# All blocks of the first norm through HBM, loads asked for by ScalarE; rounded low-rank parts; last norm in smaller parts

## The diff under test

Blocks 2 and 3 take the same way as the others: normalised in place, stored, loaded back regrouped, transposed by VectorE; TensorE's transposes (`to_features`) and ScalarE's copies out of PSUM (`take_features`) go. All loads back are issued by ScalarE's queue and not by SyncE's. The low-rank part of P2, one float32 product before, is split and made of three f32r products as in the other phases; its split operand lies in the memory of accumulator zone 3. In the last block of the last norm VectorE takes three quarters of the row and ScalarE one, and the third quarter is stored by a transfer of its own. Waits on the removed semaphores become waits on `lt_low`.

```diff
@@ -45,20 +45,19 @@
 SC_STEP = [(ph, u // 4) for _, ph, u in SC_AT]
 SM_IN_AT = [(0, 1), (0, 2), (0, 3), (0, 3)] + SC_STEP[4:]
 EXP_AT = [(ph + (s + 1) // 4, (s + 1) % 4) for ph, s in SM_IN_AT]
-ROWS_AT = [(MO, 10, 3), (MO, 11, 1), (MO, 11, 2), (MO, 11, 3),
+ROWS_AT = [(MO, 10, 3), (MO, 11, 1), (MO, 11, 1), (MO, 11, 2),
            (MF, 0, 3), (MF, 0, 3), (MF, 1, 0), (MF, 1, 1)]
-LT_AT = [(MO, 12, 5), (MO, 12, 11)]
-YST_AT = [(MO, 11, 0), (MO, 11, 2), None, None,
+YST_AT = [(MO, 11, 0), (MO, 11, 2), (MO, 11, 2), (MO, 11, 3),
           (MF, 1, 0), (MF, 1, 0), (MF, 1, 1), (MF, 1, 2)]
-YLD_AT = [(MO * NPH + 11) * 4 + 3, (MO * NPH + 12) * 4 + 1, None, None] + [
+YLD_AT = [(MO * NPH + 11) * 4 + s for s in (3, 4, 5, 6)] + [
     (m * NPH + ph) * 4 + s for m, ph, s in
     ((MF, 1, 2), (MF, 1, 2), (MF, 1, 3), (MF, 2, 0))]
-TURN_AT = [(MO, 12, 2), (MO, 13, 0), None, None,
+TURN_AT = [(MO, 12, 1), (MO, 12, 3), (MO, 13, 0), (MO, 13, 1),
            (MF, 2, 0), (MF, 2, 1), (MF, 2, 2), (MF, 2, 3)]
 LRA_AT = [(MF, 0, 5), (MF, 0, 8), (MF, 0, 11), (MF, 1, 8),
           (MF, 4, 8), (MF, 4, 11), (MF, 5, 5), (MF, 5, 8)]
-PART_HI_AT = [(MF, 5, 0), (MF, 6, 1), (MF, 10, 1), (MF, 12, 1)]
-PART_LO_AT = [(MF, 5, 1), (MF, 6, 2), (MF, 10, 2), (MF, 12, 2)]
+PART_HI_AT = [(MF, 1, 0), (MF, 2, 2), (MF, 6, 1), (MF, 10, 1), (MF, 12, 1)]
+PART_LO_AT = [(MF, 1, 1), (MF, 2, 3), (MF, 6, 2), (MF, 10, 2), (MF, 12, 2)]
 GT_AT = [(MF, 2, 8), (MF, 7, 11)]
 
 V_LOADS = {0: (0,), 1: (1, 2), 2: (3,), 3: (4,), 4: (5,), 5: (6,), 6: (7,)}
...
@@ -364,22 +363,8 @@
                                   "(u t) (g d) -> (t g) u d", u=8, g=16),
                               ).then_inc(S[f"vt{b % 8 % 5}"], 16)
 
-            def load_y(n):
-
-                sync.wait_ge(S[f"yst{n}"], 16)
-                for g in range(4):
-                    r = rows(upper_lower(MO, n // 4), n % 4)[32 * g:32 * g + 32]
-                    for k in range(2):
-                        f = k * 1024 + g * 256
-                        sync.dma_start(
-                            out=r[:, :, k * 256:(k + 1) * 256],
-                            in_=d_y[n].rearrange("(a p) f -> p a f", a=4)[:, :, f:f + 256],
-                            ).then_inc(S[f"yld{n}"], 16)
-
             load_first()
             for w in range(1, NPAIR):
-                for n in at_step(YLD_AT, w - 7):
-                    load_y(n)
                 for m, ph in ((MV, 10), (MO, 0)):
                     n = w - (m * NPH + ph) * 4 - 10
                     for b in V_LOADS.get(n, ()):
...
@@ -391,8 +376,11 @@
                 sync.dma_start(out=d_out[512 + tb * 128:640 + tb * 128, 0:1024].rearrange(
                     "p (a e) -> p a e", a=2), in_=rows(zone(MF)[0], tb)[:, 0:2]
                     ).then_inc(S[f"out_l{tb}"], 16)
+            sync.wait_ge(S["fin_dve"], 5)
+            sync.dma_start(out=d_out[896:1024, 1024:1536], in_=rows(zone(MF)[0], 3)[:, 2]
+                           ).then_inc(S["out_l3"], 16)
             for tb in range(4):
-                sync.wait_ge(S[f"out_l{tb}"], 16)
+                sync.wait_ge(S[f"out_l{tb}"], 32 if tb == 3 else 16)
                 sync.wait_ge(S[f"out_r{tb}"], 16)
 
 
...
@@ -614,25 +601,13 @@
                                      start=(u % 4 == 0), stop=(u % 4 == 3))
                 inst.then_inc(S["av_mm"], 1)
 
-            def to_features(n, ib):
-
-                if n == 2:
-                    pe.wait_ge(S["eye_ld"], 16)
-                pe.wait_ge(S["ln_nrm"], n + 1)
-                for kc in range(16):
-                    inst = pe.matmul(PS[:, ib * 512 + kc * 128:ib * 512 + (kc + 1) * 128],
-                                     turned(n)[:, kc * 128:(kc + 1) * 128], I128,
-                                     is_transpose=True, start=(kc % 4 == 0), stop=(kc % 4 == 3))
-                inst.then_inc(S["lt_mm"], 1)
-
             def low_rank_in(n, b):
 
                 i, tb = n // 4, n % 4
                 if n == 0:
                     pe.wait_ge(S["eye_ld"], 16)
                     pe.wait_ge(S["la_ld"], 16)
-                    pe.wait_ge(S["lt_up"], 2)
-                    pe.wait_ge(S["lt_low"], 2)
+                    pe.wait_ge(S["lt_low"], 4)
                 if n == 4:
                     pe.wait_ge(S["la_diff"], 1)
                     pe.wait_ge(S["s1_sum"], 20)
...
@@ -655,14 +630,11 @@
 
                 pi, q = PHASES[ph]
                 cols = slice(q * 512, (q + 1) * 512)
-                if pi == P2:
-                    pe.wait_ge(S["gt_out"], 1)
-                    pe.wait_ge(S["lb0_ld"], 16)
-                    trio = ((MIDT[0], LB_L0),)
-                else:
-                    pe.wait_ge(S["part_lo"], {P3: 2, P7: 3, P4: 4}[pi])
-                    mh, ml, bh, bl = [a.bitcast(F32R) for a in (MID_HI, MID_LO, LB_HI, LB_LO)]
-                    trio = ((mh, bh), (mh, bl), (ml, bh))
+                pe.wait_ge(S["part_lo"], {P2: 2, P3: 3, P7: 4, P4: 5}[pi])
+                mh, ml = MID_HI.bitcast(F32R), MID_LO.bitcast(F32R)
+                bh, bl = (LB_HI_0, LB_LO_0) if pi == P2 else (LB_HI, LB_LO)
+                bh, bl = bh.bitcast(F32R), bl.bitcast(F32R)
+                trio = ((mh, bh), (mh, bl), (ml, bh))
                 for tb in banks:
                     for n, (mid, lb) in enumerate(trio):
                         inst = pe.matmul(bank(4 * (ph % 2) + tb), mid[:, tb * 128:(tb + 1) * 128],
...
@@ -857,12 +822,13 @@
                 act.activation(out=STD[:, 4 + tb:5 + tb], in_=MVT[:, 9 + 2 * tb:10 + 2 * tb],
                                func=AF.Sqrt, bias=EPSV[:]).then_inc(S["fin_std"], 1)
                 act.wait_ge(S["fin_rs"], tb + 1)
-                r = rows(zone(MF)[0], tb)[:, 2:4]
+                r = rows(zone(MF)[0], tb)[:, 2:4] if tb < 3 else rows(zone(MF)[0], tb)[:, 3]
                 act.activation(out=r, in_=r, func=AF.Identity, bias=NMR[:, tb:tb + 1],
                                scale=RSTD[:, 4 + tb:5 + tb]).then_inc(S["fin_act"], 1)
                 act.wait_ge(S["fin_act"], tb + 1)
-                act.dma_start(out=d_out[512 + tb * 128:640 + tb * 128, 1024:2048].rearrange(
-                    "p (a e) -> p a e", a=2), in_=r).then_inc(S[f"out_r{tb}"], 16)
+                to = d_out[512 + tb * 128:640 + tb * 128, 1024:2048]
+                act.dma_start(out=to.rearrange("p (a e) -> p a e", a=2) if tb < 3 else to[:, 512:1024],
+                              in_=r).then_inc(S[f"out_r{tb}"], 16)
 
             def store_y(n):
                 act.wait_ge(S["ln_nrm"], n + 1)
...
@@ -870,17 +836,22 @@
                               in_=rows(upper_lower(MO, n // 4), n % 4)
                               ).then_inc(S[f"yst{n}"], 16)
 
-            def take_features(n, ib):
-                act.wait_ge(S["lt_mm"], n - 1)
-                act.copy(out=XR[:, 0:8192].rearrange(
-                             "p (k t) -> p k t", k=16)[:, :, n * 128:(n + 1) * 128],
-                         in_=bank(ib, 4).rearrange("p (k t) -> p k t", k=16)
-                         ).then_inc(S["lt_up"], 1)
+            def load_y(n):
+
+                act.wait_ge(S[f"yst{n}"], 16)
+                for g in range(4):
+                    r = rows(upper_lower(MO, n // 4), n % 4)[32 * g:32 * g + 32]
+                    for k in range(2):
+                        f = k * 1024 + g * 256
+                        act.dma_start(
+                            out=r[:, :, k * 256:(k + 1) * 256],
+                            in_=d_y[n].rearrange("(a p) f -> p a f", a=4)[:, :, f:f + 256],
+                            ).then_inc(S[f"yld{n}"], 16)
 
             def take_low_rank(n, b):
                 act.wait_ge(S["lra_mm"], n + 1)
                 if n == 4:
-                    act.wait_ge(S["lt_low"], 6)
+                    act.wait_ge(S["lt_low"], 8)
                 tb = n % 4
                 act.copy(out=LGM[n // 4][:, tb * 136:(tb + 1) * 136],
                          in_=bank(b)[:, 0:136]).then_inc(S["lra_out"], 1)
...
@@ -897,17 +868,20 @@
             def part_high(n):
 
                 if n == 0:
+                    act.wait_ge(S["lb0_ld"], 16)
+                elif n == 1:
                     act.wait_ge(S["gt_out"], 1)
-                elif n == 1:
+                    act.wait_ge(S["gt_mm"], 1)
+                elif n == 2:
                     act.wait_ge(S["lb1_ld"], 16)
-                elif n == 2:
+                elif n == 3:
                     act.wait_ge(S["gt_out"], 2)
                 else:
                     act.wait_ge(S["lbd_ld"], 32)
-                if n != 1:
-                    act.wait_ge(S["mm"], 4 * (MF * NPH + {0: 3, 2: 9, 3: 11}[n] + 1))
-                act.copy(out=(LB_HI if n % 2 else MID_HI).bitcast(F32R),
-                         in_=(MIDT[0], LB_L1, MIDT[1], LB_D)[n]).then_inc(S["part_hi"], 1)
+                if n >= 3:
+                    act.wait_ge(S["mm"], 4 * (MF * NPH + {3: 9, 4: 11}[n] + 1))
```

(52 more changed lines are left out.)

## What the kernel has to compute

```python
x = layernorm(x + attn(x))          # q, k, v, o: x @ W.T with 2048x2048; scores are 16x16 for each token
x = layernorm(x + ffn(x))

def ffn(x):
    result = x @ base_w.T + base_b
    probs  = softmax(x @ router_w.T + router_b)             # 8 experts
    gate   = the two largest of probs, divided by their sum, 0 elsewhere
    mid    = einsum('nd,edr->ner', x, lora_A) * gate[:, :, None]
    return result + 2.0 * einsum('ner,erd->nd', mid, lora_B)
```

## Where the time went without the edit

| what | value |
|---|---|
| time, median of 3 runs | 1647.53 us (1646.98 to 1700.69) |
| the profiled execution: its own time | 1647.79 us |
| the profiled execution: span of the slowest core | 1646.2 us (cores 1643.6 to 1646.2) |
| TensorE busy | 1634.2 us, 99% |
| VectorE busy | 981.6 us, 60% |
| ScalarE busy | 590.3 us, 36% |
| granted TensorE clock | 0.998 to 0.999 on all cores |
| chain that ended last | PE 98%, DMA 1% |
| mean busy share of the DMA engines, 1229 to 1242 us | 1.06 (263 GB/s) |
| the same, 1255 to 1286 us | 0.68 (189 GB/s) |
| last ScalarE pass over 128x1024 (L861) | starts at 1641.01, 1.24 us |

### Its profile

The page is one execution under the profiler, slowest core; times in us unless marked ns, Lnnn a source line. Parts: engine busy times, 40 slices in busy tenths (PEclk is TensorE's granted clock), DMA queues, the critical chain, the costliest instruction groups (busy, mean ns, idle before and its releaser), DMA issues.

```text
span 1646.2 us, 22834 instructions; the slowest of 8 cores (1643.6 to 1646.2 us)
## 1 busy us (share of the span) xinstructions
PE 1634.2 (99%) x8396; PEld 1352.5 (82%) x8396; DVE 981.6 (60%) x1021; ACT 590.3 (36%) x647; POOL 222.4 (14%) x289
## 2 busy tenths in 40 slices
PE   9999999999999999999999999999999999999998
PEld 6888888888888887878888888888888887888886
DVE  3376555455656545657775442676776556568675
ACT  3233322233333224443344436333333232233232
POOL 0021212002121310020111100121210001111210
PEclk9999999999999999999999999999999999999999
DMA  9686899637789988796679755789899397586993
GB/s 278 200 222 146 233 252 288 183 95 173 192 207 239 287 254 267 237 284 172 179 188 251 228 168 141 185 239 228 202 268 234 94 228 189 155 191 179 233 274 106
DMA packets 111277, 344.54 MB, mean 209 GB/s; under 512 B 10272, under 2 KB 32816, under 8 KB 108352
## 3 DMA queue, kind: packets, MB, share of 16 engines
q0 software_dynamic: 42240, 173.18, 46.1%
q1 hardware_dynamic: 59344, 142.63, 27.5%
q10 hardware_dynamic: 9584, 27.27, 5.2%
HBM read 280.12 MB, written 60.82 MB: 207 GB/s over the span
## 4 chain that ended last, share of the span: by engine, by line
PE 98%; DMA 1%; ACT 0%; DVE 0%; issue 0%; SPq 0%; DVEq 0%; ACTq 0%
PE PS L588 92%; PE PS L641 2%; PE PS L611 2%; PE PS L668 1%; DMA WR<-wq 1%; PE PS L600 1%; PE PS L722 0%; PE PS L623 0%; ACT AC L861 0%; PE PS L649 0%; ACT SR L818 0%; SPq L345 0%; DVE AC L1237 0%; DVE GS L1240 0%; ACT GS L857 0%
## 5 line engine op out<-in xcount | busy, mean ns | idle before, releaser
L588 PE MATMUL PS<-WH,SR 128*128 128x512 f32 x4008 | 923.8, 391 | 0.0
L588 PEld LDWEIGHTS PS<-WH,SR 128*128 128x128 f32 x4008 | 749.1, 188 | 155.8 <-issue 1.3
L1066 DVE TENSOR_TENSOR WH<-WR,WH 128x1024 fp32r<-128x1024 f32 x278 | 340.1, 1223 | 604.8 <-ACT WH L792 604.5
L792 ACT CAST WH<-WR 128x1024 fp32r<-128x1024 f32 x278 | 293.0, 1054 | 928.5 <-PE PS L588 875.8
L588 PE MATMUL PS<-SR,WH 128*128 128x512 f32 x2640 | 598.8, 389 | 0.0
L588 PEld LDWEIGHTS PS<-SR,WH 128*128 128x128 f32 x2640 | 495.4, 188 | 103.2 <-issue 0.4
L1147 DVE TENSOR_TENSOR SR<-XR,SR 128x1024 fp32r<-128x1024 f32 x199 | 240.4, 1219 | 13.0 <-ACT SR L818 13.0
L818 ACT CAST SR<-XR 128x1024 fp32r<-128x1024 f32 x199 | 206.2, 1050 | 22.1 <-DVE XR L1132 19.0
L1079 DVE TENSOR_TENSOR AC<-AC,PS 128x2048 f32<-128x2048 f32 x69 | 155.7, 2281 | 0.0
L418 POOL DMA_DIRECT2D WR<-wv x32 | 27.5, 859 | 216.0 <-DMA WR<-wv 142.0
L418 POOL DMA_DIRECT2D WR<-bw x32 | 30.0, 975 | 194.9 <-DMA WR<-bw 136.0
(11 more groups left out here) (135 smaller groups left out, 515.4 us busy)
## 6 DMA issues: line engine op xcount, KB each, us to landing
t<-WR POOLq DMA_DIRECT2D x40, 512.0 KB, 5.7
WR<-t SPq DMA_DIRECT2D x40, 512.0 KB, 8.7
WR<-wk SPq DMA_DIRECT2D x40, 512.0 KB, 5.0
WR<-wv SPq DMA_DIRECT2D x40, 512.0 KB, 5.8
WR<-wo SPq DMA_DIRECT2D x40, 512.0 KB, 4.7
WR<-bw SPq DMA_DIRECT2D x40, 512.0 KB, 8.7
WR<-wq SPq DMA_DIRECT2D x39, 512.0 KB, 7.3
WR<-wq POOLq DMA_DIRECT2D x32, 512.0 KB, 7.5
```

What stands on the lines that cost most here:

```text
L588: inst = pe.matmul(out, stat, mov, start=(first and c == 0 and n == 0), stop=(last and c == 1 and n == 2))
L792: act.copy(out=wslot(w, 0).bitcast(F32R), in_=raw(w)).then_inc(S["w_hi"], 1)
L1066: dve.tensor_sub(wslot(w, 1).bitcast(F32R), raw(w), wslot(w, 0).bitcast(F32R)).then_inc(S["w_lo"], 1)
```

## A guess before measuring

TensorE, busy for 99% of the span, was taken as the bound: 1647.5 us less 5.5 us of gains plus 14 us of losses gave 1656 us, range 1641 to 1672.

## On the chip

Slower: a run takes 1.4% more time than it did.

The changed kernel takes 1670.82 us, against 1647.53 us before: slower by 1.41% (ratio 1.0141, 95% interval 1.0118 to 1.0164), that is by 23.2 us (19.4 to 27.0). Executions in which one die of the chip ran at a lower clock are left out of the ratio.

The account below looks back on a forecast made before the run.

Parts of the forecast that it names:

- The bound: Whole span: TensorE is busy for 99% and waits for nobody, so only its work and new waits before it count.
- The gains: TensorE work and the last block's norm: 5.0 us less work plus 0.5 us at the end, 5.5 us in all.
- The 0.5 us at the end: Last block's norm: smaller parts shorten the last ScalarE pass of 1.24 us by about half, an estimate.
- The losses: ScalarE's stream and DMA traffic: 9 us of late casts, 2 us of added traffic, 3 us in the last product; 14 us.
- the landing of the second store: ScalarE's stream: wait reached after the cast at about 1232, casts held until behind 1249; costs about 9 us.
- the added traffic: Stretch with full DMA engines: two further blocks written and read back, 4 MB, push the store's landing later; 2 us more.
- MF's part: Last product: 16 issues in a row took 11.16 us and two more groups follow; about 3 us of stall.
- The term for MO: MO: casts late behind the store's landing, 9 us, and later landing from added traffic, 2 us; 11 us.
- the 1249 us of the forecast: ScalarE's stream: the casts of 1237.28 and after come only behind this time, after the wait for the store.

## Review

### Why the prediction was right in direction and too small

The forecast was 1656 us, 8.5 us slower than before: 5.5 us of gains and 14 us of losses. The kernel came out 23.2 us slower, at 1670.8 us.

**The bound.** TensorE was said to be the bound, so that only its work and new waits in front of it count. The balance of the two traces closes on this: 20.1 us more idle time, 7.0 us of slower matmuls, 5.0 us less work, 22.1 us in all.

**The gains.** 5.0 us of TensorE work was to go. It did: 24 rounded passes took 5.9 us in place of 7.2 us and the 32 transposes of 3.8 us are gone. The 0.5 us at the end, from norming and storing the last block in smaller parts, didn't come: with the rounded part and the smaller parts alone the kernel took 0.9996 of the time before (0.9985 to 1.0007), and there the request that the smaller parts add goes out only 0.15 us sooner after the start of the last pass than the last request did before, and the span ends 4.35 us behind it and not 3.9 us.

**The losses, the step that failed.** They were put at 14 us: 9 us because ScalarE would wait for the landing of the second store before it cast weights, 2 us for the added traffic, 3 us in MF. That ScalarE's stream would be held in front of the casts was right, and MF's part was 2.0 us. The term for MO was mis-sized, at 11 us; it measured 20.9 us of waits, and about 7 us of slow matmuls, some 5 us of them right behind these waits, that the sum didn't have at all. The hold also came earlier and otherwise: not at the wait for the second store (that store landed at 1242.9, before ScalarE was free to ask) but in asking for block 0's loads, whose own wait was over at 1228.08. The first request took 11.61 us and all eight 19.15 us, with three stores of 1 MB outstanding on the same queue. With those stores left out the eight took 4.22 us, and asked for on SyncE's queue, with the stores in place, 4.17 us. So one cast more was held than was forecast: the one due at about 1230 us came at 1247.38. That the hold ended near the 1249 us of the forecast is luck, as it was reached by another way. Nor did the added traffic make the second store land later: 1242.9 us against 1243.8 us before. The durations that the prediction took for asking, 5.22 us for eight requests and 11.16 us for sixteen, were of SyncE's queue, which carried no stores of blocks.

The Trainium skill says in "DMA: Bandwidth & Descriptors", section "Issuing engines are not separate DMA queues", that transfers started by any engine run on the same 16 DMA engines, and that using several engines to start them saves only the issuing time, "which is usually small relative to the DMA itself". For most requests here the trace agrees, at about 0.5 us; with a backlog it doesn't, at 11.61 us.

**The clock.** While TensorE stood still for 14.4 us the granted clock fell from 1.00 to 0.50, and the 24 matmuls behind it took 7.21 us in place of 5.45 us. Behind the wait of 4.7 us it was at 0.50 again; behind those of 0.3 and 1.5 us it stayed at 1.00. The prediction counted waits at their own length only.

**The main cause.** In MO (the fourth of the five products) TensorE stood still for 20.9 us, because ScalarE was asking for loads in place of casting the next weights: 14.4 us of it at block 0 alone, where ScalarE asked behind three of its own stores. The matmuls that ran at the fallen clock add about 7 us, and 5.0 us of work left. Behind this hold lies a second, that shows when the first is gone: the blocks land late. From 1229 to 1268 us the DMA engines are full (busy share 1.05 to 1.09), and there the change adds 4 MB of stores and loads and lets ScalarE, which makes every weight cast, ask for all loads. A block's store takes 19 to 28 us to land and its load up to 25 us, where a step lasts 5.44 us. Engines that run in order stop for it in two places. ScalarE stops in asking: moved alone, on the kernel with only two blocks of MO through HBM, it costs 12 us (ratio 1.0072, 1.0056 to 1.0087); put back alone, it leaves 14 us (1.0085, 1.0063 to 1.0107). In those 14 us VectorE stops for the landing: 12.15 us at block 0, and TensorE waits 16.5 us. The two aren't alternatives; each is shown by itself. That the second is due to the round trip of the added blocks rests on a comparison at clocks near 0.97: with the loads back at SyncE, and two blocks' stores and loads left out, the cores took 1671.3 us and TensorE's waits for weights were 1.8 to 2.6 us; with all blocks and the transposes only moved later they took 1688.3 us and the waits were 11.4 to 15.4 us; the kernel before took 1672.2 us. How many of the 14 us it explains at full clock wasn't measured.

### What to carry to other kernels

Asking for a transfer is not free on an engine that others wait for: look at the duration of the requests in the trace, and at what is outstanding on the same queue, before moving them into a stream that carries critical work. When work is taken off the bound engine by a round trip through memory, compare the landing time of that stretch, not of a quiet one, with the steps that are left, and expect the next in-order engine to wait as soon as the first hold is removed. A wait in front of TensorE can cost more than its length: here the clock had fallen to half behind waits of 14.4 and 4.7 us.

### What was not expected of the hardware

One request for a load of 128 KB took 11.61 us of ScalarE's queue while three stores of 1 MB were outstanding on it, and single requests took up to 6.5 us in the other blocks. With three of the stores left out one still took 6.0 us, behind loads alone. On SyncE's queue the same requests took at most 2.05 us before. Taking 0.42 us off the last pass by giving a quarter of the row a transfer of its own made the end no earlier: from the last request to the end of the span went 4.35 us and not 3.9 us.
